# Routing 512 tokens at a time in a one-core attention and mixture-of-experts kernel

**Profile.** One profiled execution on the slowest core, in us unless ns is written; L12 is line 12 of the kernel. 1 busy time (PEld: TensorE's weight loads), 2 busy tenths in 40 slices (PEclk: granted clock), 3 DMA queues, 4 the chain that ended last, 5 costly groups with the idle time before them and its releaser, 6 DMA issues.

```text
span 683.3 us, 8726 instructions
## 1 busy us (share of the span) xinstructions
PE 523.0 (77%) x2408; PEld 366.2 (54%) x2408; DVE 452.4 (66%) x1021; ACT 232.3 (34%) x572; POOL 432.4 (63%) x391
## 2 busy tenths in 40 slices
PE   4996997989989899898963019999999999960000
PEld 2553555545545455555543017888888988850000
DVE  1678789889898998989986204555555555533573
ACT  2225242343324333333323003333333333320655
POOL 3445262786868868688677722777777777774332
PEclk9999899999999999999975559999999999985555
DMA  8000700114101115100011572767767767614785
GB/s 252 9 7 10 262 16 0 36 43 156 48 26 39 47 36 160 40 32 25 23 51 52 160 267 72 244 235 224 248 229 246 236 219 244 220 52 142 221 238 156
DMA packets 49460, 85.77 MB, mean 126 GB/s; under 512 B 7107, under 2 KB 31685, under 8 KB 49285
## 3 DMA queue, kind: packets, MB, share of 16 engines
q1 hardware_dynamic: 40196, 65.40, 30.0%
q0 software_dynamic: 9088, 18.76, 7.9%
q10 hardware_dynamic: 128, 1.07, 0.6%
HBM read 54.07 MB, written 34.30 MB: 129 GB/s over the span
## 4 chain that ended last, share of the span: by engine, by line
POOL 30%; issue 10%; DMA 4%; PE 3%; DVE 2%; ACT 2%; SPq 0%; POOLq 0%; ACTq 0%
POOL ytok L1043 22%; POOL disp L968 7%; DMA pf<-ytok 3%; ACT xin L621 1%; POOL pf L1049 1%; DMA disp<-x1b,slot 1%; DVE zz L929 1%; DVE stats L933 1%; POOL pf L955 1%; PE CUM L335 1%; DVE nb L923 0%; DMA xt<-disp 0%; DMA ytok<-yo,xt 0%; PE CUM L442 0%; PE CUM L443 0%
## 5 line engine op out<-in xcount | busy, mean ns | idle before, releaser
L1043 POOL DMA_INDIRECT ytok<-yo,xt x156 | 151.2, 969 | 71.4 <-issue 47.0
L955 POOL TENSOR_TENSOR pf<-qk,v 128x1024 f32<-128x1024 f32 x64 | 126.8, 1985 | 103.1 <-PE CUM L337 91.9
L335 PE MATMUL CUM<-pf,tri 128*128 128x512 f32 x256 | 130.9, 614 | 13.6 <-DVE zz L662 13.3
L913 DVE TENSOR_TENSOR raw<-CUM,raw 128x512 f32<-128x512 f32 x78 | 53.9, 692 | 60.7 <-PE CUM L444 60.7
L662 DVE TENSOR_TENSOR zz<-CUM,qs 128x1024 f32<-128x1024 f32 x64 | 77.9, 1216 | 1.4
L671 DVE TENSOR_REDUCE ctxt<-zz 128x128 f32<-128x1024 f32 x64 | 77.9, 1217 | 1.2
L335 PEld LDWEIGHTS CUM<-pf,tri 128*128 128x128 f32 x256 | 46.0, 196 | 51.5 <-issue 49.7
L968 POOL DMA_INDIRECT disp<-x,slot x64 | 63.1, 987 | 16.3 <-issue 16.0
L968 POOL DMA_INDIRECT disp<-x1b,slot x64 | 62.9, 982 | 16.6 <-issue 16.6
L492 ACT ACTIVATE ex<-QKV,c_mone 128x256 f32<-128x256 f32 x64 | 30.0, 469 | 117.1 <-PE QKV L318 117.1
L317 PE MATMUL QKV<-wqkv,xT 128*128 128x384 f32 x128 | 56.2, 522 | 17.0 <-DVE qk L635 16.2
(11 more groups left out here) (158 smaller groups left out, 952.7 us busy)
## 6 DMA issues: line engine op xcount, KB each, us to landing
split<-wpk SPq DMA_DIRECT2D x39, 640.0 KB, 4.2
xt<-disp SPq DMA_DIRECT2D x39, 260.0 KB, 4.0
pf<-ytok SPq DMA_DIRECT2D x16, 512.0 KB, 4.1
xin<-x SPq DMA_DIRECT2D x16, 256.0 KB, 3.0
wpk<-split SPq DMA_DIRECT2D x1, 4096.0 KB, 12.4
out<-xin SPq DMA_DIRECT2D x16, 256.0 KB, 2.5
ytok<-yo,xt POOLq DMA_INDIRECT x156
fill<-raw SPq DMA_DIRECT2D x2, 1040.0 KB, 6.2
```

The costliest lines, as they stand in the source:

```text
L335: last = mm(dst, tri[:], pf[:, m % PF, h * GT:(h + 1) * GT], start=True, stop=j % 2 == 0)
L913: tt(hh[:, b % 2, c, :], CUM[:, c * GT:(c + 1) * GT], sg[:, b % 2, c, :], ALU.mult).then_inc(S["h_d"], 1)
L955: gtt(pf[:, m % PF, :].rearrange("p (h e d) -> p h e d", e=D, d=D), qk[:, g % 2, j, C:].rearrange("p (h o d) -> p h o d", o=1, d=D).to_bro ...
L1043: nc.gpsimd.indirect_dma_start(ytok, bass.IndirectOffsetOnAxis(xt[:, b % XTB, j, DST_COL:DST_COL + 1].bitcast(U32), 0), yo[:, b % YB, j, : ...
```

**Old kernel.**

| | us |
|---|---|
| median of 3 runs | 685.17 |
| the profiled execution's own time | 685.09 |
| its span in the profile | 683.3 |
| VectorE busy in the span | 452.4 |
| TensorE (matmul) busy | 523.0 |
| GpSimd busy | 432.4 |

**Task.**

```python
# attention, 16 heads of 8
qkv = x @ w_qkv.T + b_qkv
q_prime, k_prime = elu(q) + 1.0, elu(k) + 1.0
kv_cumsum = cumsum(einsum('bhtd,bhte->bhtde', k_prime, v), axis=2)
context = einsum('bhtd,bhtde->bhte', q_prime, kv_cumsum)
norm = einsum('bhtd,bhtd->bht', q_prime, cumsum(k_prime, axis=2))
x = layernorm(x + (context / (norm[..., None] + 1e-6)) @ w_out.T + b_out)
# experts
probs = softmax(x @ router_kernel_DE)
weights, indices = top_k(probs, 2)
full_weights = sum(one_hot(indices) * softmax(weights)[..., None], axis=2)
fuse = silu(einsum('BSD,EDF->BSEF', x, gating)) * einsum('BSD,EDF->BSEF', x, up)
out = einsum('BSED,BSE->BSD', einsum('BSEF,EFD->BSED', fuse, down), full_weights)
x = layernorm(x + out)
```

**Change tried.** The router works on one group of 512 tokens in each batch, where before it worked on two groups in the first seven batches and on one in the last two. There are 16 batches in place of 9. The functions are the same; every loop over batches, the tile sizes (4 tiles in place of 8) and the step at which a batch is routed follow from the list.

```diff
-    BATCHES = [(0, 2), (2, 2), (4, 2), (6, 2), (8, 2), (10, 2), (12, 2), (14, 1), (15, 1)]
+    BATCHES = [(g, 1) for g in range(16)]
     NB = len(BATCHES)
     ENDS = {first + n - 1: k for k, (first, n) in enumerate(BATCHES)}
     OF = {g: k for k, (first, n) in enumerate(BATCHES) for g in range(first, first + n)}
```

**Effect.** The edit cost 5.1% of the run time.

With single groups the kernel takes 720.77 us (median of 4 runs) against 686.5 us for the kernel before on the same chip: ratio 1.051, 95% interval 1.0472 to 1.0547. It is 5% slower. The 686.5 us are the median of four runs, one of which took 1451 us; the ratio leaves that one out.

A forecast was written before the change was run, and what follows sets the result against it. In the attention stage VectorE and TensorE, both about nine tenths busy, were taken to pace each other in turns. 685 us plus 12 to 25 for groups minus 10 for scatters gave 687 to 700, taken as 692.5; range 684 to 703.

The forecast's parts named there:

- I take 6.1 to 7.1 us for each batch beside outer products: Attention stage, VectorE: routing a four-tile batch takes 5.6 us of work, more if GpSimd's products catch copies: 6.1 to 7.1 us.
- About 1.4 us of idling that stays: Attention stage: of VectorE's 3.1 us idle time in two groups, about 1.4 us remains after the change.
- 1.0 to 2.0 us more for each group, or 12 to 25 us: Attention stage: two groups cost 43.4 to 45.4 us instead of 41.4, adding 12 to 25 us over some 12.5 groups.
- 8 x 1.27 = 10.2 us less: End of attention stage: scatters start one group earlier, leaving 34 instead of 42 behind the last outer product, saving 10.2 us.
- VectorE's last slots should still come just ahead of GpSimd: End of attention stage: VectorE still computes the last token rows just before GpSimd's scatters need them; no time given.
- the experts stay as they are: Expert stage after the scatters: claimed unchanged, as was the last layernorm, so no time was added.
- The strongest way to the other side: Attention stage: VectorE fills its idle time, no small copy meets an outer product, only the shorter scatter run shows: 676 us.

**Why the prediction was wrong.**

The prediction was 692.5 us in a range of 684 to 703, a small loss; measured were 720.8 us against 686.5, a loss of 5%. The direction was right, the size was short by four fifths. Of the 27 us of loss that it missed (34.3 less the forecast 7.5), about 16 lie in the groups and about 10 behind them.

**The main cause.** In 11 of the 16 batches one small router operation of VectorE meets an outer product of GpSimd and takes 2.4 to 2.6 us in place of 0.2, until the product is over. TensorE, which takes its work in a fixed order and needs VectorE's results, idles 1.7 us more in a group, and then runs about 3 us at the 1.2 GHz level; its busy time is 2.05 us longer. That is 3.7 us for a group, measured against a kernel in which the operations that compute each token's row read or write PSUM, and batches and their number are as they are: there a group fell from 23.9 to 20.2 us and the kernel from 720.8 to 678.9 us. With pairs of groups the same edit gave 17 us only (686.8 to 669.9). What is left of the step from pairs to single groups without these waits is 8.9 us, in the traces 8.3: 8.0 us more in the groups, 6.7 us less in the scatters, and 7.0 us more behind them. That the waits carry most of the loss is shown by these runs. How much of it is the fall of the clock by itself, and how much TensorE's standing, no run separates.

**"I take 6.1 to 7.1 us for each batch beside outer products"**, made of 5.6 us of work and 0.5 to 1.5 us for operations that a product may catch. The 5.6 us were nearly right: 2.4 us for choosing the experts, 1.6 for counting, and 1.4 for computing the rows without the wait. The term for the wait was mis-sized: it was 2.4 us in each group, so about 7.9 us for a batch. In the kernel before, such waits were 1.7 us (a long copy, made only in batches of two groups) and 0.5 us in two groups. The prediction counted the loss of that copy as a gain and didn't look at what a four-element operation pays when it meets a whole product.

**"About 1.4 us of idling that stays" for two groups.** This step failed too. In the kernel before, VectorE waited 3.1 us for other engines in two groups, and the forecast let this shrink as VectorE's work grew. It was 1.3 us in each group, so 2.6 for two, all of it for TensorE's fourth projection, which came late because TensorE had stood before VectorE's results and then run at half clock. The forecast added up VectorE alone and had no term for TensorE's clock. In the kernel before, the clock had fallen to 0.50 behind two of six pauses of 2.2 us; with single groups it fell in each of the eleven groups from 112 to 374 us. That VectorE's own work doesn't set the pace by itself is shown by the run in which the computing of the rows stood at a later place, with no operation held up: VectorE's busy time fell by 2.4 us in a group, and the group took 23.75 us all the same, with TensorE standing 1.6 us at the router's logits and at half clock behind them.

**"1.0 to 2.0 us more for each group, or 12 to 25 us"** came to 3.2 us and 34.9 us, by the two steps above.

**"8 x 1.27 = 10.2 us less" at the end of the stage.** Eight scatters fewer stood behind the last outer product, as forecast (36 in place of 44; the forecast counted 34 and 42). But 6.3 us came, since GpSimd, with fewer scatters left, waited 3.3 and 0.9 us for the rows of two late batches. "VectorE's last slots should still come just ahead of GpSimd" was wrong for these, right for the last batch. And 4.8 us of it went back before the experts could start, as "the experts stay as they are" overlooked: the fill copies and first weight loads, which before began 12.6 and 7.4 us ahead of the last scatter, now begin 5.6 and 0.2 us ahead, so that more of them falls on the last scatter and the first load of rows. With three of the four weight loads issued behind the first rows, the gap shrank from 12.8 to 9.1 us, where it was 8.0 before. Of the forecast 10.2 us, 1.5 were left, and 1.4 more were lost in all that follows.

**The strongest way to the other side**, 676 us when no small copy meets an outer product, was nearly that of the kernel whose router operations work through PSUM: 678.9 us. The condition was named rightly; the given kernel just didn't meet it. That the figures lie so close is partly luck: that kernel's groups ended 7.6 us earlier than those of the kernel before and its scatters took 6.0 us less, but its experts started 6.3 us later behind them.

**What to carry to other kernels.**

Before cutting a batch in two, list the small VectorE operations that use two SBUF inputs or copy within SBUF, and look where GpSimd's long operations fall: a wait of theirs doesn't scale with their size, so twice as many batches may wait twice as often. Give such operations a PSUM operand rather than another place. In the three runs that only moved work, either TensorE waited longer for the moved result or another small operation was caught, and none gained more than 0.4%. And where two engines are both nine tenths busy, follow what a delay of the one does to the other's clock before adding up either alone.

**What the runs showed of the hardware.**

- An operation of 4 elements a partition took up to 2.61 us. It ended within 0.1 us of the end of GpSimd's product, but could begin to wait 0.4 to 0.6 us ahead of that product's recorded start, when the product followed a scatter at once (210.95 against 211.55 us). The same line 0.76 us ahead of a product (234.89 us) took 0.17 us.
- The length of a pause alone didn't tell whether TensorE's clock would fall. The kernel before paused 2.21 us at once six times: behind four of these pauses the clock stayed at 1.00, behind two it was 0.50 for about 3 us. The changed kernel paused 0.88 and 0.79 us with short matmuls between them and fell to 0.50 for about 3 us; with first pauses of 0.57 to 1.31 us it fell so in eleven groups in a row.
